# Three extra products per group of tiles on TensorE in two layers of a graph network

**Profiler page.** One profiled execution on the slowest core, in us unless ns is written; L12 is line 12 of the kernel. 1 busy time (PEld: TensorE's weight loads), 2 busy tenths in 40 slices (PEclk: granted clock), 3 DMA queues, 4 the chain that ended last, 5 costly groups with the idle time before them and its releaser, 6 DMA issues. The chain is left out here.

```text
span 4062.4 us, 49442 instructions
## 1 busy us (share of the span) xinstructions
PE 2531.2 (62%) x8612; PEld 1804.2 (44%) x8613; DVE 2313.0 (57%) x5258; ACT 1020.6 (25%) x2645; POOL 2096.3 (52%) x1798
## 2 busy tenths in 40 slices
PE   1466666666095666647666666666573677777774
PEld 0344444444043444434444444444363465555553
DVE  2454444444334555553777777777635366666665
ACT  1232222222030000002222222222363332333231
POOL 0188888888206777742444444443000465565651
PEclk9776666666596776678888888888786765666666
DMA  2477777776653333324555555554000444444442
GB/s 98 137 107 102 102 102 103 102 101 86 152 242 118 105 105 105 104 73 156 170 159 161 162 161 162 160 163 127 21 0 8 135 124 114 121 119 119 117 116 59
DMA packets 258740, 475.10 MB, mean 117 GB/s; under 512 B 47708, under 2 KB 151430, under 8 KB 255366
## 3 DMA queue, kind: packets, MB, share of 16 engines
q0 software_dynamic: 142144, 298.04, 34.1%
q1 hardware_dynamic: 116550, 176.60, 13.3%
HBM read 360.15 MB, written 114.31 MB: 117 GB/s over the span
## 5 line engine op out<-in xcount | busy, mean ns | idle before, releaser
L1005 POOL DMA_INDIRECT partial<-msg,idx x440 | 712.9, 1620 | 178.1 <-DMA partial<-msg,idx 79.6
L1204 POOL DMA_INDIRECT t3rows<-wh_table,t3idx x448 | 490.1, 1094 | 556.1 <-DVE t3idx L1430 244.7
L1204 POOL DMA_INDIRECT t2rows<-kv_table,t2idx x448 | 451.2, 1007 | 570.0 <-PE t2pM L1243 264.5
L1058 POOL DMA_INDIRECT g1msg<-rel_table,g1idx x440 | 417.7, 949 | 322.0 <-DVE g1idx L1095 188.3
L1071 PE MATMUL g1pM<-g1msg,g1oh 128*128 128x256 f32 x880 | 338.8, 558 | 227.9 <-DMA g1msg<-rel_table,g1idx 166.0
L1243 PE MATMUL t3pM<-t3rows,t3oh 128*128 128x264 f32 x896 | 393.2, 613 | 118.1 <-DVE t3rows L1427 118.1
L968 PE MATMUL pE<-table,join 128*128 x880 | 380.4, 601 | 100.2 <-ACT join L981 97.2
L1243 PE MATMUL t2pM<-t2rows,t2oh 128*128 128x264 f32 x896 | 321.7, 519 | 166.0 <-DVE t2rows L1427 166.0
L1071 PEld LDWEIGHTS g1pM<-g1msg,g1oh 128*128 128x128 f32 x880 | 239.2, 282 | 327.9 <-DVE acc L1084 256.8
L1243 PEld LDWEIGHTS t3pM<-t3rows,t3oh 128*128 128x128 f32 x896 | 260.1, 304 | 199.2 <-issue 122.9
L1084 DVE TENSOR_TENSOR acc<-acc,g1pM 128x256 f32 x440 | 185.1, 421 | 247.6 <-PE g1pM L1071 188.9
(11 more groups left out here) (334 smaller groups left out, 3940.6 us busy)
## 6 DMA issues: line engine op xcount, KB each, us to landing
t2bl<-ldst_seq SPq DMA_DIRECT2D x112, 256.0 KB, 5.4
t3bl<-ldst_seq SPq DMA_DIRECT2D x112, 256.0 KB, 4.0
bs<-src_seq SPq DMA_DIRECT2D x110, 256.0 KB, 3.9
rel_table<-ry SPq DMA_DIRECT2D x26, 1024.0 KB, 3.8
partial<-acc SPq DMA_DIRECT2D x4, 3328.0 KB
part<-partial SPq DMA_DIRECT2D x4, 3200.0 KB, 22.7
t2rows<-kv_table,t2idx POOLq DMA_INDIRECT x448, 3.7
t3rows<-wh_table,t3idx POOLq DMA_INDIRECT x448, 2.8
```

The costliest lines, as they stand in the source:

```text
L1005: nc.gpsimd.indirect_dma_start(partial, bass.IndirectOffsetOnAxis(ap=idx[:, q % R0, i:i + 1], axis=0), msg[:, q % R0, i, :], None, compute ...
L1058: nc.gpsimd.indirect_dma_start(msg[:, q, i, :], None, rel_table, bass.IndirectOffsetOnAxis(ap=idx[:, q, i:i + 1], axis=0)).then_inc(filled ...
L1204: nc.gpsimd.indirect_dma_start(rows[:, k, i, :], None, table_of, bass.IndirectOffsetOnAxis(ap=idx[:, k, i:i + 1], axis=0)).then_inc(gather ...
```

**Timings so far.**

| what | value |
|---|---|
| time, median of 3 runs | 4065.1 us (4063.88 to 4066.83) |
| the profiled execution: its time, its span | 4064.15 us, 4062.4 us |
| busy in the span: TensorE, VectorE, GpSimd, ScalarE | 62%, 57%, 52%, 25% |
| granted TensorE clock, mean over the span | 0.724 |
| layer 1, 1400 to 1500 us: TensorE, VectorE, GpSimd busy; clock | 60.22, 56.09, 75.78 us; 0.72 |
| layer 3, 3600 to 3700 us: TensorE, VectorE, GpSimd busy; clock | 73.34, 62.73, 59.56 us; 0.60 |

**Reference program.**

```python
h = jnp.maximum(_layernorm(x, axis=-1), 0.0)
x = x + _L0_gnn_ref(h, L0_gnn_weight, src, dst, edge_weight)
...
x = x + _L1_gnn_ref(h, L1_gnn_weight, src, dst, edge_type_8, edge_weight)
...
x = x + _L2_gnn_ref(h, edge_index, batch0, ...)
...
x = x + _L3_gnn_ref(h, L3_gnn_W, L3_gnn_a, src, dst)

# layer 1: one weighted row per edge, summed per relation and destination, then a block product
msg = h[edge_src] * edge_norm[:, None]
agg = jax.ops.segment_sum(msg, seg, num_segments=R * N)
out = jnp.einsum('rnbi,rbio->nbo', agg, W)
# layer 3: attention over the edges that end in a node
e = jax.nn.leaky_relu(s1[:, src] + s2[:, dst], ALPHA)
ex = jnp.exp(e - seg_max[:, dst])
attn = ex / denom[:, dst]
msg = attn[:, :, None] * Wh[:, src]
```

**Modification.** After the products of each group of layer 1, and after the expansion of each next group in layer 3, TensorE computes three more products of 512 columns from data that stands ready. They go to PSUM that nothing reads: a tensor of its own in layer 1, the second half of the expansion's buffer in layer 3, whose first half alone is used there. Layer 2 is left as it was (`dots` is true there).

```diff
                 pM = [ps(c, f"g1pM{i}", [P, 3 * 512]) for i in range(2)]
+                unread = ps(c, "g1unread", [P, 512])
...
                                 for i in range(G):
                                     nc.tensor.matmul(product(q, i), oh[:, q * G + i, :], msg[:, q, i, :],
                                                      start=True, stop=True).then_inc(summed, 1)
+
+                                for _ in range(3):
+                                    nc.tensor.matmul(unread[:, :], ident[:, :], X[:, 0:2, :].rearrange("p t f -> p (t f)"),
+                                                     start=True, stop=True)
...
                             if exists(it, k + 1):
                                 expand(it, k + 1)
+                                if not dots:
+                                    for _ in range(3):
+                                        nc.tensor.matmul(pE[(k + 1) % 2][:, 512:1024], ident[:, :],
+                                                         X[:, 0:2, :].rearrange("p t f -> p (t f)"), start=True, stop=True)
```

**Estimate beforehand.** Gathers were to bound layer 1 (0 to 10 us), and hand-overs between TensorE and VectorE layer 3, not one engine. Middle +1.5 us per four groups, 28 times, about +40 us, gave 4105 us, range 4055 to 4180.

**Effect.** Run time went up by 3.6%.

The changed kernel took 4206.44 us (median of 4 runs, 4203.02 to 4211.68), beside 4064.49 us for the kernel before (4 runs, 4055.34 to 4066.83). The ratio over the runs is 1.0355 (of the medians, 1.0349), 95% interval 1.0335 to 1.0375: slower by 142 us. The profiled execution's span is 4202.5 us, 140.1 us more than before.

The account below looks back on a forecast made before the run.

Parts of the forecast that it names:

- Layer 1, where I said that the gathers set the pace: Layer 1: gathers take 6.25 us a group, products and extras 4.7 us at the high clock; 0 to 10 us over 88 groups.
- The price of three extras: Both layers: three 512-column products a group cost 5.1 us at the low clock, an estimated 2.6 us at the doubled one.
- for one or two of the four groups: Layer 3: after the pauses on VectorE the clock is low again for one or two of four groups, 1.8 us each.
- the step that failed: Layer 3: low clock after pauses costs 1.8 us a group, giving 31 to 33 us per four groups, middle +1.5 us.
- The row that the forecast read: Layer 3, timeline before the change: products at the low clock, the expansion after them at the high one, 0.95 us.
- The length of a round before, 30.3 us: Layer 3 before: 740 records, eight to a group, in 700 us make 7.57 us a group, 30.3 us per four groups.
- A round with the clock always high, 29.9 us: Layer 3 with extras: about 24 us of TensorE work plus about 6 us of waits on VectorE per four groups.
- The other side: Layer 3: clock stays high throughout, 29.9 against 30.3 us gives back 11 us, ending at 4054 us; chance of faster 0.14.

**Why the prediction was wrong.**

The prediction was 4105 us, in a range of 4055 to 4180; the kernel took 4206.4. The direction and the layer were right, the size was not.

The main cause of the slowdown: in layer 3 the three extra products stand in TensorE's program order ahead of work that VectorE waits for, and in two of every four groups they stand behind a pause of TensorE after which it runs near 1.2 GHz. A step here is the products of one group of tiles, the expansion for the next group and the three extras; four steps make a round, with one softmax in it. The second step follows the pause in which VectorE works on the softmax, the third the wait for the rows that VectorE weights with its result.

In the first and fourth steps the extras took 2.66 us and came nearly free (0.45 and 0.32 us): in the mean of 24 rounds the products ran in 1.96 and 1.95 us where it had been 3.10 and 3.37, and waits of 0.68 and 0.87 us were gone. In the second and third steps the clock was low behind the pauses before the change and after it (products 3.79 and 3.78 us, now 3.27 and 3.44), the waits stayed, and the extras came on top: these steps grew by 2.42 and 2.10 us, and VectorE's wait for the softmax's result from 1.5 to 4.6 us a round.

With five further unread products in those two pauses, and the change otherwise as it is, the kernel took 4089.9 us: the granted clock was 1.00, the second step fell from 10.88 to 8.74 us and the third from 7.95 to 5.73, and of 142 us of slowdown 23 were left (each against the kernel before on its own chip). So some 119 us hang on the clock after the pauses; the other 23 are left at the high clock. With as many extras as the change has, but those of the first and second steps put into the pauses, the kernel took 4037.5 us, 29 less than the kernel before.

Point by point:

- Layer 1, where I said that the gathers set the pace and the clock would rise until the extras fit (0 to 10 us): right. The clock went from 0.70 to 1.00, products and extras took 2.42 + 2.74 of 6.25 us, and the layer's products ran from 1237.4 to 1785.8 us, as long as before.
- The price of three extras, 2.6 us at the high clock and 5.1 at the low one: right. The next instruction starts 2.66 us after the first extra at the high clock; steps that ran them mostly at the low one show 4.25 to 4.99 us.
- That the clock would be low again after the pauses, "for one or two of the four groups": right, and it is both steps: the products of the second met it in all of 24 rounds, those of the third in 23.
- What that costs is the step that failed. The forecast took 1.8 us a step and, in its middle, 1.9 us a round, which is one of the two steps; both would have made 29.9 + 3.6 = 33.5 us, above the 33 it gave as the upper end. Against the kernel with filled pauses the second and third steps lose 2.14 + 2.22 = 4.36 us a round. Of the missing 2.46 us, 1.7 are the step left out and 0.76 the price: 1.8 us is what the products alone lose when 3.53 us is halved. Here the products lost some 0.9 and 1.1 us, and the expansion and the extras behind them some 1.2 us a step more, as the extras ran mostly at the low clock (4.25 to 4.99 us instead of 2.82) in 23 of 48 such steps. 28 times 2.46 us is some 69 us.
- The row that the forecast read, with an expansion of 0.95 us, at the high clock, behind products at the low one, was the rarer case in the kernel before: behind the products of the second step the expansion took 1.71 or 1.72 us in 16 of 25 rounds, in the third step in 14.
- The length of a round before, 30.3 us, was mis-sized too. It came from the records in a window of 700 us; but the window began at 3200 us and the first product of the layer at 3221.5, so it is 678.5 us: 7.33 us a group, 29.3 a round; the steps' mean is 29.40. That hid about 0.9 us a round, 25 us in all.
- A round with the clock always high, 29.9 us: short by a little, 30.45 measured with the pauses filled, 15 us in all. The three terms make 109 us; the miss was 101, and 28 rounds of the mean difference overstate the layer's growth by 9.
- The other side, 4054 us if the clock stays high throughout: the mechanism was real, but it needed the extras in the pauses. At the place where the change puts them, a clock of 1.00 all through layer 3 (by five more products a round) still gave 4089.9 us; it took the move into the pauses to reach 4037.5 us, at a clock of 0.91.

The Trainium skill (TensorE: Matmul & The Clock Gate, section "Why this matters for your kernels") advises against idle gaps between bursts of matmuls, as the engine goes back to half its clock. The trace agrees: after the pause in which TensorE was busy 0.26 of 4.10 us, the granted clock was 0.53, and with the pause filled the products behind it took 2.05 us instead of 3.73 in that round.

**What to carry to other kernels.**

Work that is meant to keep TensorE's clock up belongs into the pauses of its program order, behind the instruction that another engine waits for, not ahead of it: the same twelve products a round cost 142 us ahead of the waits and gave 29 us back where half of them stood in the pauses. To price extra work on an engine with two clocks, count every pause of the loop, and allow for the low clock in everything that stands between a pause and the next hand-over, not in the first burst alone: here over half of the loss lay behind it. And take the length of a loop from the start of one round to the start of the next, not from a count in a window that begins before the loop does.

**What the runs showed of the hardware that was not expected.**

In the third step of a round the products ran near the low clock behind a wait of 1.73 to 1.82 us, ahead of which TensorE had run only a few small products: they took 2.96 to 3.88 us in 23 of 24 rounds of the changed kernel, instead of 2.04 us with two further extras put into that wait. It isn't a low clock left over from the second step: with the extras in the second and third steps alone, those of the second took 2.82 us, at the high clock, in all of 24 rounds, and the products behind the wait still 3.49 to 3.60 us.

The clock is carried from step to step. A step without extras ran its products in 1.95 us, at the high clock, after two steps that had them. And the costs don't add: six extras a round cost 35 us in the second and third steps, 52 us in the fourth and first, and all twelve 142 us, more than the sum.
